# A transformer layer on eight cores: attention scores by key block in two buffers, and scratch tensors stored by token slice

## The diff under test

Scores go to two buffers of two banks, `psab0` and `psab1`, one key block in each. Every block has its own exponential, into one of three buffers `attAB`. The value matmuls of block j-2 are issued just ahead of the scores of block j. Besides, `ys_d` and `x1_d` are laid out by token slice first, so that what a slice reads of a row is contiguous.

```diff
-                            def emit_scores2(j):
+                            def emit_scores(j):
                                 par = j % 2
-                                base = par * 1024
+                                ab = j % 3
...
                                 E.w("pe", exp_tok[par],
...
                                 mA = pe.matmul(
-                                    psabx[:, base:base + w_],
+                                    psAB[par][:, 0:w_],
...
+                                tok_mm = E.tk(mB, "pe")
+                                E.w("act", tok_mm, t_cst, av_tok[ab])
+                                src3 = psAB[par][:].rearrange(
+                                    "p (b t) -> p b t", t=512)[:, :, 0:w_]
+                                dst3 = attAB[ab][:].rearrange(
+                                    "p (b t) -> p b t", t=512)[:, :, 0:w_]
                                 eAB = act.activation(dst3, src3, AF.Exp,
                                                      bias=consts[:, 0:1],
                                                      scale=0.125)
                                 tok_e = E.tk(eAB, "act")
...
+                                if 128 * j >= tq0:
+                                    E.w("pool", tok_e, t_cm)
...
                                 exp_tok[par] = tok_e
...
-                            emis = ([(j, j + 1) for j in range(0, 4 * Q, 2)]
-                                    + [(j,) for j in range(4 * Q, jmax)])
-                            for e_, js in enumerate(emis):
-                                tok_mm = None
-                                for j in js:
-                                    tok_mm = emit_scores2(j)
-                                emit_exp(js, tok_mm)
-                                if e_ >= 1:
-                                    for j in emis[e_ - 1]:
-                                        av_last[em_ct[0] - 2] = emit_av2(j)
-                            for j in emis[-1]:
-                                av_last[em_ct[0] - 1] = emit_av2(j)
-                            t_av = av_last[em_ct[0] - 1]
-
+                                av_tok[ab] = E.tk(aB, "pe")
+
+                            emit_scores(0)
+                            emit_scores(1)
+                            for j in range(2, jmax):
+                                emit_av(j - 2)
+                                emit_scores(j)
+                            emit_av(jmax - 2)
+                            emit_av(jmax - 1)
+                            t_av = av_tok[(jmax - 1) % 3]
...
-            ysd3 = ys_d.rearrange("r (c q t) -> r c q t", q=4, t=512)
+            ysd3 = ys_d.rearrange("r (q c t) -> r q c t", c=NCH, t=512)
...
+                    ta = E.dma(ch, ytsl[par][0:64, :],
+                               ys_d[0:64, tt * 4096:(tt + 1) * 4096])
...
+                return E.dma(ch, dst[:], x1_d[:, base:base + 4096])
```

More of the change, by code:

```diff
@@ L489, in build_nc @@
                 kpadB = b2(nc.sbuf_tensor("kpadB", [128, 8 * T], BF16))
-                attX = [b2(nc.sbuf_tensor(f"attX{i}", [128, 2048], BF16))
-                        for i in range(2)]
+                attAB = [b2(nc.sbuf_tensor(f"attAB{i}", [128, 1024], BF16))
+                         for i in range(3)]
                 ytst = [b2(nc.sbuf_tensor(f"ytst{i}", [65, 1024], BF16))
@@ L541, in emit_rope @@
                     return (tok_z, tok_t2), tok_z
-                with nc.psum_tensor("psabx", [128, 2048], F32) as psabx, \
+                with nc.psum_tensor("psab0", [128, 1024], F32) as psab0, \
+                     nc.psum_tensor("psab1", [128, 1024], F32) as psab1, \
                      nc.psum_tensor("psy0", [128, 1024], F32) as psy0, \
                      nc.psum_tensor("psy1", [128, 1024], F32) as psy1:
+                    psAB = [psab0, psab1]
                     psy = [psy0, psy1]
@@ L601, in build_nc @@
                     exp_tok = [None, None]
-                    em_ct = [0]
-                    av_last = {}
-                    jslot = {}
+                    av_tok = [None, None, None]
                     evac_tok = [None, None]
@@ L641, in emit_scores2 @@
                                 mB = pe.matmul(
-                                    psabx[:, base + 512:base + 512 + w_],
-                                    kpadB[:, cch * T + 128 * j:
-                                          cch * T + 128 * j + 128],
+                                    psAB[par][:, 512:512 + w_],
+                                    kpadB[:, cch * T + 128 * j:cch * T + 128 * j + 128],
                                     qkraw[:, qcol + tqs:qcol + tq0 + 512],
                                     start=True, stop=True)
-                                return E.tk(mB, "pe")
@@ L678, in emit_exp, with emit_av @@
                                 tok_e = E.tk(eAB, "act")
[L679 to L688, removed]
+                                if 128 * j >= tq0:
+                                    E.w("pool", tok_e, t_cm)
+                                    mdst = attAB[ab][:].rearrange(
+                                        "p (b t) -> p b t", t=512)[:, :, 0:128]
+                                    mi = nc.gpsimd.tensor_tensor(
+                                        mdst, mdst,
+                                        cmask[:].unsqueeze(1)
+                                        .broadcast_to((128, 2, 128)), ALU.mult)
+                                    tok_e = E.tk(mi, "pool")
                                 exp_tok[par] = tok_e
-                            def emit_av2(j):
+                            def emit_av(j):
                                 par = j % 2
-                                slot, base = jslot[j]
+                                ab = j % 3
                                 tqs, w_ = jslice(j)
@@ L701, in emit_av2 @@
                                          j * 1056 + hA * 66 + 65],
-                                    attX[slot][:, base:base + w_],
+                                    attAB[ab][:, 0:w_],
                                     start=(j == 0), stop=(j == jmax - 1))
@@ L708, in emit_av2 @@
                                          j * 1056 + hB * 66 + 65],
-                                    attX[slot][:, base + 512:base + 512 + w_],
+                                    attAB[ab][:, 512:512 + w_],
                                     start=(j == 0), stop=(j == jmax - 1))
-                                return E.tk(aB, "pe")
-                            emis = ([(j, j + 1) for j in range(0, 4 * Q, 2)]
-                                    + [(j,) for j in range(4 * Q, jmax)])
-                            for e_, js in enumerate(emis):
-                                tok_mm = None
-                                for j in js:
-                                    tok_mm = emit_scores2(j)
-                                emit_exp(js, tok_mm)
-                                if e_ >= 1:
-                                    for j in emis[e_ - 1]:
-                                        av_last[em_ct[0] - 2] = emit_av2(j)
-                            for j in emis[-1]:
-                                av_last[em_ct[0] - 1] = emit_av2(j)
-                            t_av = av_last[em_ct[0] - 1]
+                                av_tok[ab] = E.tk(aB, "pe")
[7 more added lines that the diff above has]
+                            t_av = av_tok[(jmax - 1) % 3]
                             sp = qi % 2
@@ L733, in build_nc @@
                             ych = "dy2" if sp == 0 else "dy3"
-                            E.dma(ych, ys_d[0:65, (cch * 4 + Q) * 512:
-                                            (cch * 4 + Q + 1) * 512],
+                            ysc = Q * 4096 + cch * 512
+                            E.dma(ych, ys_d[0:65, ysc:ysc + 512],
                                   ytst[sp][:, 0:512])
-                            t_yt_dma = E.dma(ych, ys_d[65:130, (cch * 4 + Q) * 512:
-                                                       (cch * 4 + Q + 1) * 512],
+                            t_yt_dma = E.dma(ych, ys_d[65:130, ysc:ysc + 512],
                                              ytst[sp][:, 512:1024])
@@ L822, in load_proj_tt @@
                         E.w("dsc", slice_users[par])
-                    E.dma(ch, srow16[par][0:8, :], ysd3[64:65, :, tt, :].squeeze(0))
+                    E.dma(ch, srow16[par][0:8, :],
+                          ysd3[64:65, tt, :, :].squeeze(0))
                     t_srows[par] = E.dma(ch, srow16[par][8:16, :],
[L825 to L833, removed]
+                                         ysd3[129:130, tt, :, :].squeeze(0))
+                    ta = E.dma(ch, ytsl[par][0:64, :],
+                               ys_d[0:64, tt * 4096:(tt + 1) * 4096])
+                    tb = E.dma(ch2, ytsl[par][64:128, :],
+                               ys_d[65:129, tt * 4096:(tt + 1) * 4096])
                     t_ysl[par] = (ta, tb)
@@ L929, in build_nc @@
```

(17 more changed lines are left out.)

## What the kernel has to compute

```python
qkv = x @ W_attn + b_attn                      # q, k, v: 16 heads of 64; rope on q and k
att = softmax(causal(q @ k.T / 8))
x = layernorm(x + (att @ v) @ W_proj + b_proj)
...
cw = weights of the top 2 of 8 experts for each token
for e in range(8):
    g = x @ gate_up_w[e].T + gate_up_b[e]      # gate and up interleaved
    out += (swiglu(g) @ down_w[e].T + down_b[e]) * cw[:, e]
x = layernorm(x + out)
```

## Where the time went without the edit

| | before |
|---|---|
| time, median of 2 runs | 2759.63 us (2758.92 to 2760.34) |
| profiled execution, its time | 2760.41 us |
| its span (slowest core; others from 2746.0) | 2758.8 us |
| busy PE / DVE / ACT / POOL | 2172.6 / 927.8 / 926.1 / 152.9 us |
| exponential of a pair (L655), 96 times | 188.8 us, idle before it 298.6 us |
| exponential of a diagonal block (L675), 128 times | 99.1 us, idle before it 224.3 us |
| granted TensorE clock, mean of core 7 | 0.831 |

### One profiled run, no edit

How to read it: one execution, slowest core, us unless ns; L and a number is a source line. 1 busy time by engine, 2 the same in 40 slices (tenths; PEclk the granted TensorE clock), 3 DMA queues, 4 the chain that set the end, 5 groups by cost and what they waited for, 6 DMA issues and landing times.

```text
span 2758.8 us, 26902 instructions; the slowest of 8 cores (2746.0 to 2758.8 us)
## 1 busy us (share of the span) xinstructions
PE 2172.6 (79%) x8806; PEld 898.4 (33%) x8806; DVE 927.8 (34%) x1981; ACT 926.1 (34%) x1240; POOL 152.9 (6%) x247
## 2 busy tenths in 40 slices
PE   7985555555555536755999999999999999999984
PEld 3431121121112112212434434444344444444431
DVE  2034101201201014532444444444444444444446
ACT  2323333333333314512323323323233333333451
POOL 1000110110111001100000000000000000000100
PEclk9995556655555567877999999999999999999996
DMA  6200000000000044005103003021030211301003
GB/s 144 38 5 22 21 6 19 21 6 20 23 14 12 6 111 121 16 31 174 40 31 107 31 31 107 31 102 36 16 122 16 68 71 31 117 21 62 16 5 118
DMA packets 71726, 137.43 MB, mean 50 GB/s; under 512 B 5708, under 2 KB 56269, under 8 KB 66982
## 3 DMA queue, kind: packets, MB, share of 16 engines
q1 hardware_dynamic: 59412, 83.95, 10.2%
q0 software_dynamic: 9632, 47.04, 5.5%
q10 hardware_dynamic: 2546, 4.72, 0.5%
HBM read 115.76 MB, written 16.84 MB: 48 GB/s over the span
## 4 chain that ended last, share of the span: by engine, by line
PE 74%; ACT 11%; DVE 5%; issue 4%; DMA 3%; POOL 2%; ACTq 0%; DVEq 0%; SPq 0%; POOLq 0%
PE pg L1313 16%; PE pu L1321 16%; PE pd L1160 15%; ACT attX L655 7%; PE psy L698 4%; PE psabx L635 4%; PE psabx L641 4%; PE pq L443 4%; PE psy L705 3%; ACT attX L675 3%; PE pp L896 2%; POOL attX L683 2%; PE pv L464 2%; DVE acc L258 2%; DVE acc L255 1%
## 5 line engine op out<-in xcount | busy, mean ns | idle before, releaser
L1313 PE MATMUL pg<-x1sl,wg 128*128 128x512 bf16 x2048 | 496.7, 386 | 24.3 <-DMA x1sl<-x_d 21.0
L1334 ACT ACTIVATE sgt<-pg,gubs_s 128x512 bf16<-128x512 f32 x256 | 175.9, 687 | 952.4 <-PE pu L1321 952.4
L1160 PE MATMUL pd<-as,wd 128*128 128x512 bf16 x2048 | 484.9, 380 | 12.7 <-DVE acc L1170 12.1
L1321 PE MATMUL pu<-x1sl,wg 128*128 128x512 bf16 x2048 | 489.5, 382 | 0.0
L698 PE MATMUL psy<-attX,vaug 128*65 128x512 bf16 (+1 forms) x320 | 156.3, 489 | 287.7 <-ACT attX L655 161.8
L1349 DVE TENSOR_SCALAR gct<-gct 128x512 bf16<-128x512 bf16 x256 | 75.3, 294 | 781.3 <-ACT uct L1342 781.3
L1313 PEld LDWEIGHTS pg<-x1sl,wg 128*128 128x128 bf16 x2048 | 202.3, 99 | 276.8 <-issue 42.9
L655 ACT ACTIVATE attX<-psabx,consts_s 128x2048 bf16<-128x2048 f32 x96 | 188.8, 1967 | 298.6 <-PE psabx L641 298.6
L1160 PEld LDWEIGHTS pd<-as,wd 128*128 128x128 bf16 x2048 | 200.6, 98 | 257.0 <-issue 17.3
L1321 PEld LDWEIGHTS pu<-x1sl,wg 128*128 128x128 bf16 x2048 | 202.2, 99 | 248.1 <-issue 11.4
L729 DVE CAST ytst<-psy 65x1024 bf16<-65x1024 f32 x32 | 38.9, 1217 | 582.6 <-PE psy L705 582.6
(11 more groups left out here) (153 smaller groups left out, 1395.4 us busy)
## 6 DMA issues: line engine op xcount, KB each, us to landing
x1sl<-x_d SPq DMA_DIRECT2D x30, 1024.0 KB
wg<-wg SPq DMA_DIRECT2D x8, 2048.0 KB
wg<-wg POOLq DMA_DIRECT2D x8, 2048.0 KB, 20.2
wd<-wd POOLq DMA_DIRECT2D x14, 1024.0 KB, 7.2
out<-acc SPq DMA_DIRECT2D x29, 256.0 KB, 2.1
qswp<-qkraw SPq DMA_DIRECT2D x56, 128.0 KB
ys_d<-ytst SPq DMA_DIRECT2D x64, 65.0 KB
xsl<-x_t POOLq DMA_DIRECT2D x4, 1024.0 KB, 9.7
```

Of the source, the lines that this page charges most:

```text
L1160: mmd = pe.matmul(pd[dp][:, 0:512], wdb[:, (m2_ * NCH + hc_) * 128:(m2_ * NCH + hc_ + 1) * 128], asb[tp_][:, hc_ * 512:(hc_ + 1) * 512], s ...
L1313: mmg = pe.matmul(pg[hp][:, 0:512], wgb[ep][:, (hc * NCH + c) * 128:(hc * NCH + c + 1) * 128], x1sl[k % 2][:, c * 512:(c + 1) * 512], star ...
L1321: mmu = pe.matmul(pu[hp][:, 0:512], wgb[ep][:, ((hc + 8) * NCH + c) * 128: ((hc + 8) * NCH + c + 1) * 128], x1sl[k % 2][:, c * 512:(c + 1) ...
L1334: tok_sg = E.tk(act.activation(sg_t[hp][:], pg[hp][:], AF.Sigmoid, bias=gubs[:, bg:bg + 1], scale=1.702), "act")
```

## Forecast, written ahead of the run

Neither TensorE nor ScalarE was full; waits between them bound attention. Full blocks of 267 us plus diagonals of 208 us make a 475 us loop instead of 789; with some 7 us from DRAM layout, 2440 us, range 2395 to 2510.

## Measured

The kernel now needs 11.8% less time.

The kernel after takes 0.882 of the time before (95% interval 0.876 to 0.888): its times lie between 2437.7 and 2441.0 us, those of before between 2758.9 and 2760.5 us. Slower executions (8 of 12 of the kernel after, in which one die or both ran at a lower granted clock, and 5 of 10 of the kernel before) are left out of all times in this document.

A forecast was written before the change was run, and what follows sets the result against it.

The forecast's parts named there:

- the loop through one score buffer: Attention full blocks at full clock: exponential, handover and score matmuls in turn, 2.4 us for two blocks, 1.2 us each.
- At half clock TensorE was to bind: Attention full blocks at half clock: TensorE's four matmuls per block set the pace, 1.7 us a block.
- a third of the full blocks at half clock: Attention's 192 full blocks: steadier work lifts the clock, sparse diagonals drop it; 1.39 us a block, 267 us in all.
- The diagonals of a round: Four diagonal blocks ending each of 32 attention rounds, with masks and refill: 6.5 us a round, 208 us in all.
- Longer contiguous runs in DRAM: Projection and expert starts: longer contiguous DRAM runs may give some 7 us.
- strongest way to end up not faster: Attention: exponentials, masks and handovers chain, 2.9 us a full block; loop stays 789 us, time 2755 us; same 0.02, slower 0.01.
- half clock throughout: Whole kernel if the clock stayed low throughout: about 2515 us, still faster.

## Afterwards

### Why the prediction was right

The forecast was 2440 us (2395 to 2510), and the kernel took 2437.7 to 2441.0 us. The main cause is the wait: before, the value matmuls of a pair of key blocks waited for the newest exponential, which they do not read, so ScalarE and TensorE took turns. With that wait alone moved to each block's own exponential the old kernel took 2535.5 to 2539.3 us, 223 of the 322 us. Two score buffers with an exponential for each block, which let scores run under an exponential, give most of what remains, but only behind the wait: in the kernel after, with its value matmuls made to wait for the newest exponential again, a full block took 2.98 us against 2.62 before, and the kernel 2940.1 us. Of the 180 us that it lost against the kernel before, some 115 lie in the diagonal blocks, where this run waited for more than the old kernel did.

The table takes the loops apart by the starts of the score matmuls: a full block is the time from a round's first score matmul to its first diagonal one, divided by the full blocks; the diagonals run from there to the next round, in the last round to its last value matmul.

| kernel | full block, mean (192) | diagonals of a round (32) | loop |
|---|---|---|---|
| before | 2.62 us | 8.98 us | 789.4 us |
| wait moved alone | 1.84 us | 6.73 us | 567.0 us |
| buffers and single exponentials, waiting for the newest | 2.98 us | 12.56 us | 972.6 us |
| after | 1.376 us | 6.53 us | 471.6 us |
| predicted for after | 1.39 us | 6.5 us | 475 us |

And this is what the starts of the exponentials say for two full blocks in the steady state, at either level of the clock:

| kernel | half clock | full clock |
|---|---|---|
| before | 5.81 us | 4.10 us (clock raised by matmuls with zero weights in TensorE's gaps) |
| wait moved alone | 4.07 us | 3.23 us |
| buffers and single exponentials, waiting for the newest | 6.49 us | not seen |
| after | 3.36 us | 2.38 us |

Point by point:

- For full clock the prediction followed the loop through one score buffer: 1.11 us for the exponential, 0.14 for the handover, 0.65 to the start of the last score matmul and 0.5 to its end, 2.4 us for two blocks. Measured: 2.38 us. At half clock TensorE was to bind with four matmuls, 1.7 us a block; measured: 3.36 us for two, 1.68 each.
- For the clock it took a third of the full blocks at half clock and 1.39 us a block. Measured: 1.376 us on average, and the first score matmuls of 55 of the 192 full blocks are recorded at half clock (before: 178). Rounds with 4, 8 and 12 full blocks took 1.55, 1.41 and 1.30 us a block, with 26 of 32, 12 of 64 and 17 of 96 blocks at half clock. Those with four stand behind a round of diagonals alone, and a long round has more time at full clock once it is reached. The share of a third was taken without a working, so that it came out so close is luck in part.
- The diagonals of a round were put at 6.5 us, an estimate without a sum; measured: 6.53 us. Nearly all of the fall, from 8.98 to 6.73 us, comes with the moved wait.
- Longer contiguous runs in DRAM were given some 7 us, also without a sum; with the old layout and the new loop the span was 7.0 us longer.
- As the strongest way to end up not faster it named a chain of exponentials, masks and handovers in which a full block still costs 2.9 us. This chain does appear, 2.98 us a block, but only when the wait on the newest exponential is put back.

Two sums of the prediction do not come out as written: a third at 1.7 us and the rest at 1.2 make 1.37 us a block and not 1.39 (some 4 us in the loop), and half clock throughout, 192 times 1.7 us and 208 us of diagonals, gives about 2500 us and not 2515. Neither touches the argument.

What the prediction did not keep apart is wait, buffers and clock. Raising the clock alone, with matmuls of zero weights in the old kernel's gaps, gave 125 us, so part of every figure above is a clock that rose because TensorE stood less. The wait goes further: at the same full clock a pair fell from 4.10 to 3.23 us, and two buffers with single exponentials took it to 2.38 us.

The Trainium skill, "ScalarE: Activation LUTs", section What ACT_TABLE_LOAD costs, puts an activation with a pointer bias at about 280 ns and 0.833 ns per element, which is 1.99 us for 2048 and 1.13 us for 1024 columns. The traces agree, 1.97 and 1.11 us. Splitting an exponential in two costs little: ScalarE's busy time in the loop grew from 287.9 to 303.8 us.

The Trainium skill, "Perfetto Trace Analysis", section Optimizing Scalar/DVE Operations, says that breaking instructions up may let work finish sooner where an unsaturated ScalarE causes bubbles on other engines. The runs agree only in part: the split, together with the second buffer, took a full block from 1.84 to 1.376 us once the consumers waited for their own piece, and from 2.62 to 2.98 us while they waited for the newest.

### What to carry to other kernels

In a loop in which two engines hand work back and forth, write down for each wait which instruction the data come from and which one the token names; a shared token that is set anew before the consumer is emitted makes the consumer wait one step too far. Fix this first, and only then split tiles or add buffers, since a split under a wrong wait only multiplies handovers (here 3.24 us a block against 2.9, both at half clock). Where TensorE sits at half clock, say what share of a gain is the clock: work that does nothing, put into its gaps, puts a number on that share (here 125 of 322 us).

### What the runs showed that was not expected

Masks on GpSimd, 667 ns as a rule, took up to 1749 ns on the profiled core of the kernel after and at most 832 ns on that of before. Over all eight cores, 107 of 1024 masks took over 720 ns in the kernel after and 18 before. The line view of the masks of after (count, least/median/greatest ns, first and last start):

```profile
L660 POOL TENSOR_TENSOR attAB<-attAB,cmask_s x128: 661/667/1749, 201.5 to 671.7; 128x256 bf16<-128x256 bf16 x128
```

The same view of before:

```profile
L683 POOL TENSOR_TENSOR attX<-attX,cmask_s x128: 662/666/832, 200.5 to 988.4; 128x256 bf16<-128x256 bf16 x128
```

The timeline of after has a stretch where GpSimd and VectorE meet:

```profile
474.64 2.37 POOL L660 TENSOR_TENSOR attAB<-attAB,cmask_s 128x256 bf16<-128x256 bf16 x2 [0.86 <-ACT attAB L652]
475.26 1.23 DVE L520 TENSOR_TENSOR rt<-qswp,ss 128x2048 bf16<-128x2048 bf16 x1 [3.03 <-DMA qswp<-qkraw]
...
476.59 1.50 DVE L533 TENSOR_TENSOR qkraw<-rt 64x2048 bf16<-64x2048 bf16 x1
477.15 0.29 PE L674 MATMUL psy<-attAB,vaug 128*65 128x128 bf16 x1 [1.10 <-POOL attAB L660]
...
477.35 0.63 PE L635 MATMUL psab<-qkraw 128*128 128x512 bf16 x1
...
478.50 2.12 ACT L652 ACTIVATE attAB<-psab,consts_s 128x1024 bf16<-128x1024 f32 x2 [3.42 <-PE psab L641]
...
481.86 2.17 ACT L652 ACTIVATE attAB<-psab,consts_s 128x1024 bf16<-128x1024 f32 x2 [1.23 <-PE psab L641]
```

Two masks take 2.37 us while VectorE's rotary multiply runs; the next VectorE instruction takes 1.50 instead of 1.22 us, and the last value matmul waits for the mask. Each of the 107 long masks overlapped a VectorE instruction, and no mask without one took more than 672 ns. The rotary work of the next chunk is issued in the third round of each chunk and now still runs when that round's diagonals come: those took 6.87 us on average, against 6.11 and 6.17 us in the second and fourth rounds. The last chunk has no next one and issues no rotary work; its third round's diagonals took 6.04 us with no mask over 667 ns, those of the seven other chunks 6.60 to 7.37 us, so the overlap is worth some 7 us here. The Trainium skill, "SBUF — State Buffer", section SBUF: two separate sides, says that VectorE and GpSimd share a port pair: a VectorE instruction with two SBUF inputs and a GpSimd one that reads SBUF lock each other out, and the one that starts first holds the pair for its whole instruction. The overlap in these rows agrees with it, but no run isolated the port as the reason.

The same rows show the clock's part: after the sparse stretch to 477.3 us the matmul is recorded at 0.63 us, half clock, and the next two blocks' exponentials start 3.36 us later instead of 2.38.
